# One queue reordered, one group packed two slots sooner, one eviction ahead of the first scores, 24 filler matmuls: four small moves in a fused attention and feed-forward layer

## The chip, the cores and the metric

The kernel runs on one core of one Trainium2 chip. The metric is device time in microseconds (us) of one execution; three runs are timed and their median is taken. Lower is better. TensorE (PE) does the matmuls, VectorE (DVE), ScalarE (ACT) and GpSimd (POOL) the elementwise work, and SyncE (SP) issues most of the DMAs.

## What is computed

One transformer layer on x of shape (2, 2048, 512): windowed attention with 16 heads, then a feed-forward part with ternary weights, each between two layer norms and with a residual.

```python
x = x + _layernorm(_L0_attn_ref(_layernorm(x), W_qkv, W_out, b_out))
x = x + _layernorm(_L0_ffn_ref(_layernorm(x), W_up, W_gate, W_down))
# attention: rotary q and k, window of 128 keys back, softmax, times v, times W_out, plus b_out
# feed-forward: scale = mean(|w|); wq = clip(round(w/scale), -1, 1) * scale
#               (silu(x @ wu.T) * (x @ wg.T)) @ wd.T, hidden width 2048
```

## The kernel before

The 4096 tokens are cut into 8 **tiles** of 512. The 16 heads are 4 **groups** of 4 heads. The attention of a tile is 32 **units** (4 groups x 4 token blocks x 2 pairs of heads), and the whole program is one loop over **slots** s, one per unit, that all five engines run in step: `i, u = divmod(s, 32)` gives tile and unit. In slot s TensorE turns the probabilities of unit s-1 (`transpose_probs`, L1517, in the first 58 slots only), computes the scores of unit s+2 (`score`, L1505 to L1509), does a piece of projection work from a table (`FIRST_FILLER`, `FILLER`, `LATER_FILLER`: Q, K and Y at L1566 and L1576, V at L1557), the weighted values of unit s-3 (L1541), and from slot 58 on one feed-forward product (`ff_work`, L1629) and two or four down products (L1647). After the last attention unit only the feed-forward is left.

**How q and k reach the scores.** The projection of a group (tile 0: groups 2 and 3 in its own slots, groups 0 and 1 ahead of the loop in `PREPARED`) leaves PSUM in `empty` on DVE: a product with the cosine (L1224) and a shuffle (L1225). GpSimd multiplies by the sine (L857) and adds (L863, `rot`), ScalarE rounds to f16 (`rotated_high`, L1035, `split`), GpSimd makes the low word (`low`, L882, `r_lo_done`). SP then **spills** `split` to DRAM (`spill_q` L646, `spill_k` L659) and, when that has landed, **packs** it into `Qp` and `Kp`, four DMAs each (`pack_q` L572, `pack_k` L577). The first score of a group waits for all eight. Which slot spills and packs which group stands in the table `moves` (group 3: slots 16, 17, 18, 19), with another table, `later`, from tile 2 on.

**What else SP carries, in order.** SP's queue is in order, and a wait of one entry holds up all behind it. In each slot it issues: the turned planes, the turned probabilities from slot 58 (`turn`, L632), weight pieces for the sums of |w| (`load_for_sum`, L568, into `room`), the moves above, tables, weight pieces to be made ternary (`load_for_cut`, L615), and then `turn_hidden_input` (L625), which turns the normalised feed-forward input `xs` into `xT`. A half tile (256 tokens) has two of those, five and two slots ahead of its first feed-forward product, so for the first one in slots 53 and 56; the product at slot 58 waits for both.

**The start.** TensorE computes the layer-norm transposes and Q, K, V of group 0 and Q, K of group 1 of tile 0, with short runs of matmuls on a constant between them (`keep_busy`, `WARM_UP`, L1595), then `score(0)` and `score(1)`. DVE evicts those jobs in the order of `PREPARED`, but puts `logits(0)` and `logits(1)` (L1288) ahead of the last, K of group 1. ScalarE has the rounding of that K behind `exp(0)` and `exp(1)` in slot 0, ahead of its part of the weight sums (L1124).

Of the kernel before, what the change touches and what calls it, by code (L numbers as in the profile page):

```python
# [46 lines left out]
HT = 2  # L47
HALVES = 2 * NM
# [17 lines left out]
FEWER_PROBS = 60  # L66
T_BY_DMA, OT_BY_DMA = 3, 1
U16 = mybir.dt.uint16
WARM_UP = [14, 0, 4, 2, 3]
ROUNDER = 1.5 * 2.0 ** 23  # L70


# [146 lines left out]
PREPARED = [(kind, idx, 0) for kind, idx in BEFORE]  # L219
# [30 lines left out]
def ff_first_slot(half):  # L250
    return FF_FIRST + 2 * PAIRS * half
# [37 lines left out]
def layer(nc, x, w_qkv, w_out, b_out, w_up, w_gate, w_down, cos_t, sin_t, bands, ident_in, out):  # L289
    with ExitStack() as ctx:  # L290
# [296 lines left out]
        def _(sp):  # L587
# [29 lines left out]
            def turn_hidden_input(n):  # L617

                half, t = divmod(n, HT)
                sp.wait_ge(xs_lo_done, n + 1)  # L620
                at_least(sp, gate_done, (half - 1) * PAIRS)
                if half == 1:
                    homed = [m for m in range(3 * PIECES) if cut_home(m) == 2]
                    sp.wait_ge(cut_done, 2 * (homed[-1] + 1))
                sp.dma_start_transpose(out=xT[:, half % 2, t], in_=xs[:].rearrange("p s k -> p (s k)")  # L625
                                       ).then_inc(ff_turned[t], 16)

            def turn(U):

                at_least(sp, av_done, U + 1 - TURNED)  # L630
                sp.wait_ge(p_lo_done, U + 1)
                sp.dma_start_transpose(out=turned[:, U % TURNED],  # L632
                                       in_=parts[:, U % PARTS].rearrange("p s k -> p (s k)")
                                       ).then_inc(p_turned[U % TURNED], 16)
# [42 lines left out]
            def load_tables(tile):  # L677
# [5 lines left out]
            moves = {0: [(spill_k, 1, 0)], 1: [(pack_k, 1, 0)],  # L683
                     2: [(carry_k, 0, 0)], 4: [(spill_q, 2, 0)], 5: [(pack_q, 2, 0), (carry_v, 0, 0)],
                     6: [(spill_k, 2, 0)], 8: [(pack_k, 2, 0)],
                     10: [(carry_k, 1, 0)], 13: [(carry_v, 1, 0)],
                     16: [(spill_q, 3, 0)], 17: [(pack_q, 3, 0)], 18: [(spill_k, 3, 0)], 19: [(pack_k, 3, 0)],
                     20: [(carry_k, 2, 0)], 21: [(carry_v, 2, 0)],
                     24: [(spill_q, 0, 1)], 25: [(spill_k, 0, 1), (pack_q, 0, 1)], 26: [(pack_k, 0, 1)],
                     27: [(carry_k, 3, 0)], 29: [(carry_v, 3, 0)],  # L690
                     30: [(spill_q, 1, 1)], 31: [(pack_q, 1, 1)]}

            later = {16: [], 10: [(spill_q, 3, 0)], 15: [(pack_q, 3, 0)], 17: [(spill_k, 3, 0)], 18: [(pack_k, 3, 0)],
                     19: [], 30: [(spill_q, 1, 1)]}
            later[10] += moves[10]
# [32 lines left out]
            for s in range(END):  # L728
                i, u = divmod(s, UNITS)
                for job in planes_at(s - 1, SPLIT_X, SPLIT_O):  # L730
                    turn_planes(job)
                if BY_PE <= s < ALL_UNITS:
                    turn(s)
                for m in range(AHEAD, 3 * PIECES):
                    if s == load_slot(m):
                        load_for_sum(sp, m)
                for move, g, ahead in later[u] if i >= 2 and u in later else moves.get(u, ()):
                    if i + ahead < NM and s >= 2:
                        move(i + ahead, g)
                if s == 10:  # L740
                    sp.dma_start(bias_bc[:], b_out.rearrange("(a n) -> a n", a=1).to_broadcast([P, D])
                                 ).then_inc(bias_in, 16)
                    sp.dma_start(Wo[:], w_out.rearrange("(c p) n -> p c n", p=P)).then_inc(wo_in, 16)
                if u == 19 and i + 1 < NM:
                    load_tables(i + 1)
                for m in range(3 * PIECES):
                    if s == cut_load_slot(m):
                        load_for_cut(m)
                for half in range(HALVES):
                    for t in range(HT):  # L750
                        if s == ff_first_slot(half) - 5 + 3 * t:
                            turn_hidden_input(half * HT + t)
                first_load = 22 if i else 27
                if first_load <= u < first_load + TT and i + 2 < NM:
                    load_x(i + 2, u - first_load)
                if u in (2, 14) and 1 <= i <= NM:
                    for t in range(HT):
                        load_x1(i - 1, (0 if u == 2 else HT) + t)
                for half in range(HALVES):
                    for t in range(HT):  # L760
                        if s == ff_first_slot(half) + 2 * (PAIRS + DOWN_LAG) + t + 3:
                            store(half * HT + t)
# [438 lines left out]
        def _(dve):  # L1201
# [234 lines left out]
            dve.wait_ge(tables_scaled, 2)  # L1436
            for job in PREPARED[TT + 2:-1]:
                empty(job)
            dve.wait_ge(band_in, 32)
            logits(0)  # L1440
            logits(1)
            empty(PREPARED[-1])

            for s in range(END):
                i, u = divmod(s, UNITS)
# [43 lines left out]
        def _(pe):  # L1489
            def score(U):  # L1490

                i, u = divmod(U, UNITS)
                g, t, pair = u // STEPS, u // 2 % TT, u % 2
                if u % STEPS == 0:

                    n = i * NG + g
                    pe.wait_ge(q_packed, 64 * (n + 1))
                    pe.wait_ge(k_packed, 64 * (n + 1))
                at_least(pe, logit_done, U - 1)
                for a in range(2):  # L1500
                    head = 2 * pair + a
                    q = Qp[:, g % 2, head, t * P:(t + 1) * P]
                    at = a * 2 * P
                    if t == 0:
                        pe.matmul(S_ps[U % 2][:, at:at + P], q, Kc[:, 4 * g + head, :], start=True, stop=True)  # L1505
                        e = pe.matmul(S_ps[U % 2][:, at + P:at + 2 * P], q, Kp[:, g % 2, head, 0:P],  # L1506
                                      start=True, stop=True)
                    else:
                        e = pe.matmul(S_ps[U % 2][:, at:at + 2 * P], q, Kp[:, g % 2, head, (t - 1) * P:(t + 1) * P],  # L1509
                                      start=True, stop=True)  # L1510
                e.then_inc(score_done, 1)
# [81 lines left out]
            def keep_busy(count):  # L1593
                for _ in range(count):
                    pe.matmul(O_ps[:, 0:P], ones, ones, start=True, stop=True)  # L1595
# [61 lines left out]
            for kind, g, tile in PREPARED:  # L1657
                whole = () if kind == "T" else (0, 1, 2, 3)
                fill(kind, g, tile, whole)
                if kind == "T":  # L1660
                    keep_busy(WARM_UP[g + 1])
            score(0)
            score(1)

# [69 lines left out]
```

## Time and profile before

| | before |
|---|---|
| three runs | 1332.03, 1332.74, 1336.45 us (median 1332.74) |
| the profiled execution | 1331.47 us |
| its span, first to last instruction | 1329.3 us |
| mean granted TensorE clock | 0.993 |
| busy: PE, DVE, ACT, POOL | 1290.9, 940.9, 795.7, 709.4 us |

The span is what the trace shows instruction by instruction; 2.2 us of the profiled execution lie around it. Times in rows count from the span's start. The chain that ended last (followed back from the last instruction) is TensorE for 87% of the span. f32 matmuls show as two records for each matmul in the program.

### The profile page before, as it was taken

The page shows a single profiled execution, that of the slowest core. Times are in us where ns is not written, and L with a number is a line of the kernel's source. Part 1 is how long each engine was busy: PE and PEld are TensorE (multiplying, and loading weights), DVE is VectorE, ACT ScalarE, POOL GpSimd, SP SyncE. Part 2 cuts the span into 40 slices and gives each one's busy share as a digit, 9 for nine tenths or more (in the row PEclk, how much of TensorE's full clock was granted, in tenths as well). Part 3 has the DMA queues.
Part 4 walks back from the last instruction along what each step waited for, and adds up shares of the span by engine and source line. Part 5 has one row for each costly group of instructions (what it writes and reads, how often), then busy time and mean ns, then how long its engine had stood idle before and what let it go on. Part 6 is the DMA issues. An engine that isn't in the chain of part 4 may idle for free.

```text
span 1329.3 us, 28328 instructions
## 1 busy us (share of the span) xinstructions
PE 1290.9 (97%) x9948; PEld 907.8 (68%) x9948; DVE 940.9 (71%) x2421; ACT 795.7 (60%) x1468; POOL 709.4 (53%) x959
## 2 busy tenths in 40 slices
PE   8879998999999999999999999999999999999997
PEld 5566765767677676777677676777667777666775
DVE  6777986776778767886778767787778767634333
ACT  3797786666666665657566566656656566533332
POOL 3356686745655556555456456555465463425432
PEclk9899998999999999999999999999999999999999
DMA  7996766966587577876678756876768746610000
GB/s 231 291 290 219 226 180 160 199 127 133 130 171 171 109 162 138 163 152 125 137 150 171 137 124 140 175 159 116 150 121 170 135 97 123 126 35 25 25 17 32
DMA packets 397276, 190.75 MB, mean 143 GB/s; under 512 B 318800, under 2 KB 372432, under 8 KB 397136
## 3 DMA queue, kind: packets, MB, share of 16 engines
q1 hardware_dynamic: 396272, 187.37, 63.7%
q8 instruction: 80, 1.31, 0.4%
q10 hardware_dynamic: 864, 1.57, 0.4%
q14 instruction: 60, 0.49, 0.1%
HBM read 84.48 MB, written 25.17 MB: 82 GB/s over the span
## 4 chain that ended last, share of the span: by engine, by line
PE 87%; DVE 4%; ACT 3%; DMA 2%; issue 2%; POOL 1%; SPq 1%; ACTq 0%; POOLq 0%; DVEq 0%
PE J L1629 29%; PE Y L1647 16%; PE J L1566 14%; PE J L1576 8%; PE J L1557 7%; PE S L1629 5%; PE O L1541 4%; PE S L1509 3%; PE Y L1517 1%; DVE prob L1288 1%; DMA W<-in_w_qkv 1%; DMA spill<-split 1%; ACT prob L1041 1%; DVE turned L1298 1%; PE S L1505 1%
## 5 line engine op out<-in xcount | busy, mean ns | idle before, releaser
L1647 PE MATMUL Y<-down_q,room 128*128 128x512 fp8e4 x1024 | 262.3, 379 | 0.6 <-DVE room L1356 0.6
L1566 PE MATMUL J<-xnT,W 128*128 128x512 f32 x512 | 245.4, 606 | 1.3 <-ACT xnT L1000 1.2
L1041 ACT ACTIVATE prob<-prob,peak 128x256 f32<-128x256 f32 x512 | 229.7, 498 | 16.5 <-DVE peak L1288 16.3
L1288 DVE CUSTOM_DVE_ANT_0 prob<-S,band,neg_score_scale 128x256 f32<-128x256 f32 x512 | 225.6, 478 | 14.3 <-PE S L1506 8.0
L1629 PE MATMUL J<-xT,up_q 128*128 128x256 f16 x1776 | 213.7, 274 | 3.6 <-DMA xT<-xs 3.6
L1629 PE MATMUL J<-xT,gate_q 128*128 128x256 f16 x1760 | 210.2, 273 | 4.1 <-DVE room L1342 4.1
L1094 ACT ACTIVATE room<-J,sig_scale 128x512 f32<-128x512 f32 x111 | 76.3, 687 | 220.4 <-PE J L1629 220.4
L1629 PEld LDWEIGHTS J<-xT,up_q 128*128 128x128 fp8e4 x1776 | 174.1, 98 | 48.2 <-issue 3.7
L1629 PEld LDWEIGHTS J<-xT,gate_q 128*128 128x128 fp8e4 x1760 | 171.3, 98 | 49.4 <-DVE room L1342 8.7
L1342 DVE SCALAR_TENSOR_TENSOR room<-room,J 128x512 f32<-128x512 f32 x111 | 76.3, 688 | 177.9 <-ACT room L1094 177.8
L891 POOL TENSOR_TENSOR o_n<-o_raw,rinv 128x128 f32<-128x128 f32 x128 | 54.2, 424 | 262.4 <-DVE rinv L1317 262.4
L903 POOL TENSOR_TENSOR room<-room 128x512 f16<-128x512 f32 x127 | 149.2, 1175 | 68.3 <-ACT room L1100 68.3
L1303 DVE SCALAR_TENSOR_TENSOR parts<-prob,parts 128x512 f16<-128x512 f32 x198 | 167.9, 848 | 1.2 <-ACT parts L1057 1.2
L1100 ACT ACTIVATE room<-room 128x512 f16<-128x512 f32 x128 | 79.9, 624 | 139.2 <-DVE room L1350 139.2
L857 POOL TENSOR_TENSOR swp<-swp,sinT 128x512 f32<-128x512 f32 x62 | 96.1, 1549 | 104.8 <-DVE swp L1225 104.8
L1541 PEld LDWEIGHTS O<-Vp,turned 128*128 128x128 f16 x1792 | 89.4, 97 | 90.3 <-issue 78.0
L1566 PEld LDWEIGHTS J<-xnT,W 128*128 128x128 f32 x512 | 89.7, 194 | 70.9 <-issue 68.3
L1647 PEld LDWEIGHTS Y<-down_q,room 128*128 128x128 f16 x1024 | 86.3, 97 | 67.7 <-issue 5.6
L1557 PE MATMUL J<-W,xnT 128*128 128x128 f32 x1024 | 128.4, 277 | 0.0
L1057 ACT ACTIVATE parts<-prob 128x512 f16<-128x512 f32 x198 | 122.3, 618 | 4.1 <-DMA turned<-parts 3.9
L1557 PEld LDWEIGHTS J<-W,xnT 128*128 128x128 f32 x1024 | 121.0, 192 | 4.2 <-issue 3.8
L1350 DVE SCALAR_TENSOR_TENSOR room<-J,room 128x512 f32<-128x512 f32 x110 | 75.9, 690 | 63.7 <-PE J L1629 37.9
(159 smaller groups left out, 2020.0 us busy)
## 6 DMA issues: line engine op xcount, KB each, us to landing
spill<-split SPq DMA_DIRECT2D x64, 256.0 KB, 2.7
Qp<-spill SPq DMA_DIRECT2D x127, 128.0 KB, 2.9
Kp<-spill SPq DMA_DIRECT2D x125, 128.0 KB, 3.0
x_in<-in_x SPq DMA_DIRECT2D x32, 256.0 KB, 3.4
X<-in_x SPq DMA_DIRECT2D x32, 256.0 KB, 3.7
out_x<-X SPq DMA_DIRECT2D x32, 256.0 KB, 3.3
Kc<-Kp SPq DMA_DIRECT2D x32, 128.0 KB, 3.3
room<-in_w_gate SPq DMA_DIRECT2D x8, 512.0 KB, 7.1
```

Of the source, the lines that this page charges most:

```text
L857: pool.tensor_tensor(swp[:], swp[:], sinT[:], ALU.mult).then_inc(sin_done, 1)
L903: pool.tensor_tensor(h[:, q % HELD, 1, :], hid[:, q % 2, :], h[:, q % HELD, 0, :], ALU.subtract).then_inc(h_lo_done, 1)
L1041: e = nc.scalar.activation(prob[:, prob_home(U), a, :], prob[:, prob_home(U), a, :], ACT.Exp, bias=peak[:, prob_home(U), a:a + 1], scale=-1.0)
L1057: nc.scalar.activation(parts[:, U % PARTS, 0, :], prob[:, prob_home(U)].rearrange("p h k -> p (h k)"), ACT.Copy, scale=P_SCALE).then_inc(p ...
L1288: e = nc.vector.tensor_tensor_reduce(out=prob[:, prob_home(U), a, :], in0=S_ps[U % 2][:, a * 2 * P:(a + 1) * 2 * P], in1=mask[:], scale=ne ...
L1303: nc.vector.scalar_tensor_tensor(parts[:, U % PARTS, 1, :], prob[:, prob_home(U)].rearrange("p h k -> p (h k)"), P_SCALE, parts[:, U % PAR ...
L1541: e = pe.matmul(dst, turned[:, U % TURNED, 4 * part + 2 * a + key_tile, :], v, start=(n == 0), stop=(n == 3))
L1557: e = pe.matmul(dst[:, t * P:(t + 1) * P], xnT[:, c, t * P:(t + 1) * P], W[:, 2, c, g * P:(g + 1) * P], start=(c == 0), stop=(c == DC - 1))
L1566: e = pe.matmul(dst[:], W[:, part, c, g * P:(g + 1) * P], xnT[:, c, :], start=(c == 0), stop=(c == DC - 1))
L1576: e = pe.matmul(dst[:], oT[:, c, g * P:(g + 1) * P], Wo[:, c, :], start=(c == 0), stop=(c == NG - 1))
L1629: e = pe.matmul(dst[:, a * HT * P:(a + 1) * HT * P], w[:, k, c * P:(c + 1) * P], xT[:, half % 2, :, part * DC + k, :], start=(k == 0 and p ...
L1647: e = pe.matmul(Y_ps[t][:], h[:, q % HELD, part, (a * HT + t) * P:(a * HT + t + 1) * P], down_q[:, 2 * pair + a, :], start=(pair == 0 and ...
```

## The change

Four edits:

1. In SP's slot, the loop that issues `turn_hidden_input` moves up, from behind the moves, the tables and `load_for_cut` to ahead of `load_for_sum` and the moves.
2. A table `first` for tile 0 spills and packs group 3 in slots 14, 15, 16, 17 in place of 16, 17, 18, 19.
3. DVE evicts the last prepared job (K of group 1) ahead of `logits(0)` and of the wait for the masks.
4. TensorE runs 24 more matmuls on the constant between the prepared jobs and `score(0)`.

```diff
-WARM_UP = [14, 0, 4, 2, 3]
+WARM_UP = [14, 0, 4, 2, 3, 24]
...
+            first = {14: [(spill_q, 3, 0)], 15: [(pack_q, 3, 0)], 16: [(spill_k, 3, 0)], 17: [(pack_k, 3, 0)],
+                     18: [], 19: []}
...
+                for half in range(HALVES):
+                    for t in range(HT):
+                        if s == ff_first_slot(half) - 5 + 3 * t:
+                            turn_hidden_input(half * HT + t)
                 for m in range(AHEAD, 3 * PIECES):
                     if s == load_slot(m):
                         load_for_sum(sp, m)
-                for move, g, ahead in later[u] if i >= 2 and u in later else moves.get(u, ()):
+                for move, g, ahead in first[u] if i == 0 and u in first else later[u] if i >= 2 and u in later else moves.get(u, ()):
...
-                for half in range(HALVES):
-                    for t in range(HT):
-                        if s == ff_first_slot(half) - 5 + 3 * t:
-                            turn_hidden_input(half * HT + t)
...
+            empty(PREPARED[-1])
             dve.wait_ge(band_in, 32)
             logits(0)
             logits(1)
-            empty(PREPARED[-1])
...
                     keep_busy(WARM_UP[g + 1])
+            keep_busy(WARM_UP[-1])
             score(0)
             score(1)
```

SP in slots 13 to 19 of tile 0, before (`Vc` is the carry of slot 13, `xT` and `X1` here are homes of weight pieces, `room` holds pieces to be summed; `spill` with `r_lo_done` and the `Qp` and `Kp` rows are group 3):

```order
L675 DMA Vc<-Vp 128x264 [waits av_done]
L615 DMA xT<-in_w_up 128x1024
L568 DMA room<-in_w_down 128x2x512 [waits abs_done] x2
L646 DMA spill<-split 128x2x512 [waits q_packed,r_lo_done]
L572 DMA Qp<-spill 32x4x512 [waits score_done,q_spilled]
L572 DMA Qp<-spill 32x4x512 x3
L568 DMA room<-in_w_down 128x2x512 [waits abs_done]
L659 DMA spill<-split 128x2x512 [waits k_packed,r_lo_done]
L615 DMA X1<-in_w_up 128x1024
L568 DMA room<-in_w_down 128x2x512 [waits abs_done]
L577 DMA Kp<-spill 32x4x512 [waits k_carried1,score_done,k_spilled]
L577 DMA Kp<-spill 32x4x512 x3
```

And with the change:

```order
L675 DMA Vc<-Vp 128x264 [waits av_done]
L646 DMA spill<-split 128x2x512 [waits q_packed,r_lo_done]
L615 DMA xT<-in_w_up 128x1024
L568 DMA room<-in_w_down 128x2x512 [waits abs_done]
L572 DMA Qp<-spill 32x4x512 [waits score_done,q_spilled]
L572 DMA Qp<-spill 32x4x512 x3
L568 DMA room<-in_w_down 128x2x512 [waits abs_done]
L659 DMA spill<-split 128x2x512 [waits k_packed,r_lo_done]
L577 DMA Kp<-spill 32x4x512 [waits k_carried1,score_done,k_spilled]
L577 DMA Kp<-spill 32x4x512 x3
L568 DMA room<-in_w_down 128x2x512 [waits abs_done]
```

The K packs of group 3 now stand ahead of two weight loads that they stood behind, and the Q spill ahead of three.

SP around slot 56, before (`spill` is group 0 of tile 2, the `L625` row the second half of the first feed-forward input):

```order
L615 DMA X1<-in_w_down 128x2x512 [waits cut_done]
L591 DMA x_in<-in_x 128x512 [waits job_full] x2
L646 DMA spill<-split 128x2x512 [waits q_packed,r_lo_done]
L615 DMA X1<-in_w_down 128x2x512 [waits cut_done]
L625 DMA_TRANSPOSE xT<-xs 128x8x128 [waits xs_lo_done]
L591 DMA x_in<-in_x 128x512 [waits job_full]
```

And with the change:

```order
L615 DMA X1<-in_w_down 128x2x512 [waits cut_done]
L591 DMA x_in<-in_x 128x512 [waits job_full] x2
L625 DMA_TRANSPOSE xT<-xs 128x8x128 [waits xs_lo_done]
L646 DMA spill<-split 128x2x512 [waits q_packed,r_lo_done]
L615 DMA X1<-in_w_down 128x2x512 [waits cut_done]
L591 DMA x_in<-in_x 128x512 [waits job_full]
```

The transposing DMA is now ahead of the spill and of one weight load.

## Rows read from the trace of the kernel before

**Rows 1.** Windows: length; PE, PEld, DVE, ACT, POOL busy; clock; DMA share; GB/s.
```profile
360.00:700.00 340.00, 340.00 (x2670) 238.94 (x2669) 258.11 (x659) 208.46 (x384) 192.25 (x246) 1.00 0.73 148
```
**Rows 2.** TensorE's waits up to 215 us: total, times, longest.
```profile
PE O L1541 <- DVE o_raw L1312: 9.2, 11, 1.4
```
**Rows 3.** Timeline of TensorE around group 3's first score: start, length, [idle before].
```profile
94.39 2.81 PE L1566 MATMUL J<-xnT,W 128*128 128x512 f32 x6 [0.25 <-ACT xnT L1000]
...
100.61 0.22 PE L1505 MATMUL S<-Kc,Qp 128*128 128x128 f16 x1 [2.69 <-issue]
...
100.83 4.49 PE L1566 MATMUL J<-xnT,W 128*128 128x512 f32 x6
```
**Rows 4.** Windows, TensorE alone: length, busy (count), clock, DMA share, GB/s.
```profile
101.00:104.00 3.00, 3.00 (x5) 0.63 1.08 363
```
**Rows 5.** Timeline of SP's issues, group 3 of tile 0.
```profile
82.68 0.71 SPq L646 DMA_DIRECT2D spill<-split  x1
88.03 1.75 SPq L572 DMA_DIRECT2D Qp<-spill  x4
...
90.36 0.41 SPq L659 DMA_DIRECT2D spill<-split  x1
...
94.98 1.75 SPq L577 DMA_DIRECT2D Kp<-spill  x4
```
**Rows 6.** Timeline of POOL, the low words of group 3's Q and K.
```profile
73.15 1.16 POOL L882 TENSOR_TENSOR split<-rot,split 128x512 f16<-128x512 f32 x1
...
82.18 1.17 POOL L882 TENSOR_TENSOR split<-rot,split 128x512 f16<-128x512 f32 x1
```
**Rows 7.** Timeline of ScalarE around group 3's first score.
```profile
101.96 0.91 ACT L1041 ACTIVATE prob<-prob,peak 128x256 f32<-128x256 f32 x2 [1.37 <-DVE peak L1288]
106.06 0.60 ACT L1050 ACTIVATE turned<-Y 128x512 f16<-128x512 f32 x1 [3.20 <-PE Y L1517]
```
**Rows 8.** Windows, as rows 1.
```profile
80.00:100.00 20.00, 14.14 (x136) 11.38 (x134) 13.22 (x42) 20.00 (x43) 7.54 (x12) 1.00 0.90 282
```
**Rows 9.** Timeline of SP around slot 56.
```profile
206.88 0.38 SPq L646 DMA_DIRECT2D spill<-split  x1
...
207.82 1.23 SPq L625 DMA_TRANSPOSE xT<-xs  x1
```
**Rows 10.** Timeline of DVE, second half of the first feed-forward input.
```profile
202.50 1.42 DVE L1336 SCALAR_TENSOR_TENSOR xs<-xf,xs 128x512 f16<-128x512 f32 x1
```
**Rows 11.** Timeline of TensorE around the first feed-forward product.
```profile
212.51 3.57 PE L1629 MATMUL J<-xT,up_q 128*128 128x256 f16 x16 [3.64 <-DMA xT<-xs]
...
216.30 3.49 PE L1566 MATMUL J<-xnT,W 128*128 128x512 f32 x6
...
219.88 1.91 PE L1629 MATMUL J<-xT,gate_q 128*128 128x256 f16 x16
```
**Rows 12.** Timeline of TensorE at the start.
```profile
11.43 0.83 PE L1595 MATMUL O<-xf 128*128 128x128 f32 x6
...
22.88 7.03 PE L1566 MATMUL J<-xnT,W 128*128 128x512 f32 x16
32.99 0.22 PE L1505 MATMUL S<-Kc,Qp 128*128 128x128 f16 x1 [3.07 <-DMA Kp<-spill]
...
34.88 3.62 PE L1566 MATMUL J<-xnT,W 128*128 128x512 f32 x4
```
**Rows 13.** Timeline of POOL, the sum for Q of group 1.
```profile
29.64 1.26 POOL L863 TENSOR_TENSOR rot<-rot,swp 128x512 f32<-128x512 f32 x1
```
**Rows 14.** Timeline of ScalarE, the rounding of K of group 1.
```profile
39.28 0.63 ACT L1035 ACTIVATE split<-rot 128x512 f16<-128x512 f32 x1 [3.11 <-POOL rot L863]
```
**Rows 15.** Windows, TensorE alone, as rows 4.
```profile
38.00:40.00 2.00, 2.00 (x8) 0.50 1.05 405
```
**Rows 16.** Timeline of SP in a later tile, K packs of group 2.
```profile
591.21 1.95 SPq L577 DMA_DIRECT2D Kp<-spill  x4
```
**Rows 17.** Timeline of TensorE, the first score of that group.
```profile
615.45 0.22 PE L1505 MATMUL S<-Kc,Qp 128*128 128x128 f16 x1
```

## The prediction

> **What bounds the kernel now.** I read the windows first, because a share over the whole span hides stages. From 360 to 700 us TensorE is busy for all 340 of 340 us at the full clock (1.00, which is 2.4 GHz) [rows 1]. Nothing in the change takes work from TensorE, so that stretch cannot get shorter. What can be gained lies where TensorE waits, and nearly all of that is ahead of 215 us. The list of waits up to there shows eleven short ones for the reduction of the weighted values, 9.2 us together, none over 1.4 [rows 2]; the change doesn't touch them. Three long ones are left, and the edits act at those places: 3.07 us before the first score [rows 12], 2.69 us before group 3's first score [rows 3], 3.64 us before the first feed-forward product [rows 11].
>
> Each of the three costs more than its length, which the rows behind it show. After the 2.69 us the six records of L1566 take 4.49 us, where the same six took 2.81 just ahead [rows 3], and the granted clock is 0.63 on average in that stretch, so partly the lower level, 1.2 GHz [rows 4]. After the 3.64 us the up product takes 3.57 where the gate product takes 1.91, and six records of L1566 take 3.49 [rows 11]. After the 3.07 us four records take 3.62 [rows 12], and the clock is 0.50 at 38 to 40 us [rows 15].
>
> **Edit 1, the hidden input ahead of the spill.** The data are ready when DVE ends L1336, at 202.50 + 1.42 = 203.92 [rows 10]. SP issues the transposing DMA at 207.82, because it stands behind the spill of Q, which waits for its low word and goes out at 206.88 [rows 9]. TensorE starts at 212.51, so issue to use is 4.69 us [rows 9, 11]. Now it goes out at 203.92 and is there by 208.61. TensorE was ready at 212.51 - 3.64 = 208.87: the wait goes, with 0.26 us to spare. What comes back: 3.64 us of wait, 3.57 - 1.91 = 1.66 us of the up product at the lower clock, 3.49 - 2.81 = 0.68 us of L1566 [rows 3, 11], **6.0 us** together. The lower bound is 3.6 (the clock falls all the same), the upper 6.0. What is late next would be the gate product, which needs DVE's product of the up result; the fill of some 2.8 us between them covers ACT and DVE passes of 0.7 us each. The spill loses nothing: it waits until 206.88 either way, and the transposing DMA takes 1.23 us of SP ahead of that.
>
> The same reorder acts in the 12 later halves that overlap attention: an issue of 1.23 us goes ahead of whatever moves its slot has. I cost that at nothing, since the K packs of a later group, in a slot that has a hidden input, go out at 591.21, and the first score that needs them is at 615.45 [rows 16, 17]. Less their issue of 1.95 and some 4 us of landing, 18 us of cover are left for 1.23 us.
>
> **Edit 2, group 3 two slots sooner.** Q's low word ends at 73.15 + 1.16 = 74.31, K's at 82.18 + 1.17 = 83.35 [rows 6]. So the Q spill can go out from 74.3 on, not at 82.68 [rows 5]. The K spill goes out at 83.4 in place of 90.36. Spill to pack took 88.03 - 82.68 = 5.35 and 94.98 - 90.36 = 4.62 us [rows 5], so the K packs go out at about 88.7, 6.2 us sooner than 94.98. TensorE got its first score at 100.61, so with the same landing the packs are there at 94.4; it wants them at 100.61 - 2.69 = 97.92 [rows 3]. The wait goes with 3.5 us to spare. Back come 2.69 us and 4.49 - 2.81 = 1.68 us of clock, 4.37 us. ScalarE must give the same, as it is busy for all of 80 to 100 us [rows 8]; it idles for 1.37 + 3.20 = 4.57 us around the wait [rows 7], so it can. I take off 0.4 us for a short wait of the kind in [rows 2] that comes up behind it: **4.0 us**, between 2.7 and 4.6. What is held up: the weight loads that were ahead of the spills now stand behind them, in a stretch where the DMA engines are nearly full. Their pieces are summed or rounded several slots after they are loaded, and the packs leave the queue before 91 us rather than 97.
>
> **Edits 3 and 4, the start.** Without the filler, edit 3 alone would do this: K of group 1 can be evicted once GpSimd has added Q's, at 29.64 + 1.26 = 30.90 [rows 13]. GpSimd first makes Q's low word, some 1.2 us [rows 6], then multiplies and adds, 1.26 each, so K's sum is ready by 35.5 at the latest, and ScalarE, idle for 3.11 us ahead of 39.28 [rows 14], rounds at 36.2: 3.1 us sooner.
>
> The filler takes part of that back. Six records of it took 0.83 us [rows 12]; less 0.28 for the last to drain, 0.11 each. 24 matmuls are 48 records, 5.3 us. They start when the prepared jobs end, near 29.8 (22.88 + 7.03, less the drain) [rows 12], and end at 35.0. The score could start at 32.99. So the first score, the logits and the exponentials are 2.0 us later, and ScalarE rounds K at 38.2, 1.1 us sooner than 39.28. TensorE gets more back: sixteen records in 7.03 us are 0.44 each, so the four that took 3.62, until 38.5, take 1.8, and the 1.5 us from there to 40 take half [rows 15]. That is 2.6 us against 2.0. So both chains come out of the start 0.6 to 1.1 us earlier. The upper end is 3.1 us (edit 3 whole). The lower is -2.0 (the late score is never made good).
>
> I take **0.5 us**. The DMA engines are at 1.05 of their share at 38 to 40 us [rows 15], and what follows waits for weight pieces that they bring. The Trainium skill ("DMA: Bandwidth & Descriptors", "Queues, rings and completion order") says that an engine's queue is one ring on each DMA engine, and that descriptors are consumed in ring order. By that rule a spill issued 1 us earlier behind the same bytes lands no earlier, and the term is 0 rather than 1.0; the full share in the row agrees with a filled ring, but no row shows the landing of a spill moved alone.
>
> **The sum.** 6.0 + 4.0 + 0.5 = 10.5 us. Against the profiled execution, 1331.47 - 10.5 = 1321.0; its span would be 1318.8. The median shown is 1.27 above the profiled execution, so for a median of runs I say 1332.74 - 10.5 = **1322.2 us**.
>
> **The rivals.**
>
> *One of the two large waits is filled by another (chance 0.22).* For: TensorE's readiness for the up product leaves the transposing DMA only 0.26 us; ScalarE is full from 80 to 100 us [rows 8], and any late weight piece stops it. A stall that remains in part keeps its clock cost too. Edit 1 failing leaves 4.5 us of gain, 1328.2; edit 2 failing leaves 6.5, 1326.2. Against: the margins worked out above.
>
> *The start gives its upper end (0.08).* If the spills land as soon as they are issued, and ScalarE is the chain all the way, edit 3 brings up to 3.1 us: 1332.74 - 13.1 = 1319.6, and a little under with edit 2 at its upper end.
>
> *The stalls only move (0.08).* The pieces of ternary weight, the loads and the packs are the same bytes. If the DMA engines bound the first 200 us, TensorE would wait elsewhere, and the time stays at 1329 to 1336. For: share 1.05 and 1.08 [rows 4, 15]. Against: over 80 to 100 us the share is 0.90 [rows 8], so the stretch that gets the spills has room in it.
>
> *Slower than before (0.03).* One mechanism: the hidden input ahead of the packs in every later half. If a pack were already the last thing that a score waits for, each of the 12 later halves would lose 1.23 us, 14.8 us in all: 1332.74 + 14.8 - 10.5 = 1337.0. It decides from the point where the 18 us of cover [rows 16, 17] is under 1.23. I see nothing near that.
>
> *The changed order isn't what it says.* It is: the rows of both programs show both moves.
>
> **How the numbers follow.** The forecast has 0.59. Its own range is 1320 to 1325. To hold 8 in 10 the range goes down to 1318.0 (start and edit 2 at their upper ends) and up to 1328.0, the two cases in which one large wait remains. A difference of 0.3%, 4.0 us, is about what measurements of this kernel can tell from none. All of the forecast, the upper end of the start and most of the first rival are faster by more than that: 0.59 + 0.08 + 0.22 = 0.89. Within it 0.08, slower 0.03.
>
> **What the changed profile would show.** Edit 1: the transposing DMA issued some 3 us ahead of the Q spill, no wait of L1629 for `xT`, and 1.9 us for the first up product. Edit 2: K packs of group 3 issued six us or so ahead of the score, which has no wait before it; clock 1.00 from there to the end of the tile. Edits 3 and 4: 48 records of filler ending near 35 us, the first score then, clock 1.00 from 34 to 41 us, and K's rounding near 38.2. From 360 us on, the same busy share and the same rows, only earlier. The prediction is wrong if L1629 still waits for `xT`, if ScalarE shows new waits for `room`, or if the stretch behind 360 us grows any idle time.

## The result and the profile after

| | us |
|---|---|
| before, median of 6 runs | 1333.09 (1332.03 to 1336.45) |
| after, median of 6 runs | 1328.94 (1327.53 to 1331.63) |
| ratio, 95% interval | 0.9974 [0.9963, 0.9986] |
| profiled execution after, its span, its clock | 1331.63, 1329.5, 0.992 |

About 4 us faster, where 10.5 were forecast, and outside the range. The profiled execution is the slowest of its six; the spans of the others are 1325.4 to 1327.4. So the rows are read for where waits are, and the medians for what they cost.

Windows of after, with the columns of [rows 1]:
```profile
360.00:700.00 340.00, 340.00 (x2669) 238.94 (x2667) 258.00 (x659) 208.30 (x383) 191.91 (x245) 1.00 0.72 148
76.00:86.00 10.00, 9.96 (x101) 9.83 (x102) 6.89 (x23) 8.94 (x20) 7.67 (x10) 0.83 1.00 379
80.00:100.00 20.00, 17.24 (x178) 14.75 (x178) 14.03 (x47) 19.64 (x41) 7.05 (x12) 1.00 0.83 260
220.00:230.00 10.00, 8.07 (x57) 5.33 (x57) 6.10 (x17) 8.11 (x15) 8.18 (x8) 0.84 0.96 214
110.00:120.00 10.00, 8.20 (x41) 5.36 (x42) 7.26 (x24) 8.51 (x18) 6.44 (x8) 0.66 0.26 84
```
Three of the same stretches before:
```profile
76.00:86.00 10.00, 8.79 (x102) 8.42 (x102) 7.59 (x25) 9.28 (x19) 7.30 (x11) 1.00 1.03 386
220.00:230.00 10.00, 9.12 (x79) 6.67 (x76) 7.13 (x19) 6.33 (x12) 7.39 (x7) 1.00 0.64 137
110.00:120.00 10.00, 9.60 (x62) 5.64 (x63) 9.34 (x32) 10.00 (x22) 8.07 (x10) 1.00 0.36 111
```
The middle is untouched, as forecast. TensorE is busier from 80 to 100 us than in [rows 8], but the two later stretches now have more idle time and a mean clock between its two levels, where it was 1.00.

**Group 3.** SP's issues of after, then TensorE, then DVE (start, length, [idle before]); the first two answer to [rows 5] and [rows 3], and the last row is DVE's same product before:
```profile
76.44 0.42 SPq L646 DMA_DIRECT2D spill<-split  x1
...
85.70 2.39 SPq L572 DMA_DIRECT2D Qp<-spill  x4
...
88.67 0.41 SPq L659 DMA_DIRECT2D spill<-split  x1
94.00 1.75 SPq L577 DMA_DIRECT2D Kp<-spill  x4
...
97.77 0.57 SPq L681 DMA_DIRECT2D sinT<-in_sin_t  x1
```
```profile
96.97 2.81 PE L1568 MATMUL J<-xnT,W 128*128 128x512 f32 x6 [0.25 <-ACT xnT L1002]
...
100.33 0.22 PE L1507 MATMUL S<-Kc,Qp 128*128 128x128 f16 x1
...
100.55 2.79 PE L1568 MATMUL J<-xnT,W 128*128 128x512 f32 x6
...
107.90 0.40 PE L1543 MATMUL O<-Vp,turned 128*128 128x66 f16 x8 [1.85 <-DVE o_raw L1314]
...
111.80 1.09 PE L1519 MATMUL Y<-ident,prob 128*128 128x128 f32 x4 [2.57 <-DVE turned L1300]
```
```profile
105.51 0.69 DVE L1226 TENSOR_TENSOR rot<-J,cosT 128x512 f32<-128x512 f32 x1 [3.52 <-issue]
```
```profile
101.96 0.69 DVE L1224 TENSOR_TENSOR rot<-J,cosT 128x512 f32<-128x512 f32 x1
```
The wait ahead of the score is gone and the six records run at 2.79, as forecast. But 5 us on, DVE stands for 3.52 us. Its product needs the second tile's rotary tables; the sine table, issued at 97.77, took 7.7 us to land, so until 105.5. In the profile before it took 4.5 us from 97.25 and landed at 101.75. That is 1.14 us after the first score had started, but DVE was busy with that score's logits until 101.92, so nobody waited for it: the late packs had covered it. Edit 2 itself made the tables later. Before, they followed the K packs at once (the packs' issue ends at 96.73, the tables start at 96.83); now three weight loads of 512 KB (issued at 95.80, 96.27 and 96.79) stand between them. So the packs passed three loads, where two were counted ahead of the prediction. TensorE pays 1.85 and 2.57 us, then runs at 1.09 where 0.63 was usual. And the Q spill took 9.26 us from its issue to the packs' (76.44 to 85.70), not 5.35. SP's queue is in order, so the K spill behind it went out at 88.67, not 83.4, and the K packs 1 us sooner than before, not 6.2.

**The hidden input.** SP, TensorE and ScalarE of after, to set beside [rows 9] and [rows 11]:
```profile
207.88 1.24 SPq L625 DMA_TRANSPOSE xT<-xs  x1
210.80 0.38 SPq L646 DMA_DIRECT2D spill<-split  x1
...
216.77 1.25 SPq L632 DMA_TRANSPOSE turned<-parts  x1
```
```profile
212.63 1.91 PE L1631 MATMUL J<-xT,up_q 128*128 128x256 f16 x16
...
217.41 1.91 PE L1631 MATMUL J<-xT,gate_q 128*128 128x256 f16 x16
...
226.65 3.43 PE L1631 MATMUL J<-xT,gate_q 128*128 128x256 f16 x16 [1.68 <-DVE room L1344]
```
```profile
221.89 0.63 ACT L1059 ACTIVATE parts<-prob 128x512 f16<-128x512 f32 x1 [3.90 <-DMA turned<-parts]
```
The first up product waits for nothing and takes 1.91, exactly the forecast. The next transposing DMA on this queue, that of the probabilities, takes 5.0 us to land, and ScalarE waits 3.90 us to reuse their buffer. Its sigmoid (L1096), which comes behind that in the program, starts at 225.21, DVE's product at 225.91, and the second gate product at 226.65. It gets a wait of 1.68 us and takes 3.43 where 1.91 is usual: the wait and the lower clock that edit 1 had removed from the first up product. This transfer was no faster before:
```profile
213.16 1.25 SPq L632 DMA_TRANSPOSE turned<-parts  x1
```
```profile
228.08 1.92 PE L1629 MATMUL J<-xT,gate_q 128*128 128x256 f16 x16 [0.65 <-DVE room L1342]
```
Issued at 213.16 it took 5.4 us, but TensorE's own wait and lower clock held everything else back, ScalarE did not wait, and the second gate product waited 0.65 us.

**The start.** TensorE of after, for [rows 12]:
```profile
29.61 5.52 PE L1597 MATMUL O<-xf 128*128 128x128 f32 x48
34.97 0.22 PE L1507 MATMUL S<-Kc,Qp 128*128 128x128 f16 x1
```
48 records ending at 35, the score 2.0 us later: as forecast. The second K of group 1 is rounded at 38.07 (forecast 38.2), yet its packs go out at 45.83, before at 45.87. ScalarE's sum over weights that comes next waits for its piece, first before and then after:
```profile
53.13 1.06 ACT L1124 ACTIVATE room<-room 128x1024 f32<-128x1024 f32 x1 [2.00 <-DMA room<-in_w_up]
```
```profile
54.57 1.06 ACT L1126 ACTIVATE room<-room 128x1024 f32<-128x1024 f32 x1 [4.68 <-DMA room<-in_w_up]
```
ScalarE is ready 1.2 us sooner (49.89 against 51.13) and starts 1.4 us later. TensorE waits 3.10 us behind it, ahead of 58.21, where it waited 0.97 ahead of 56.77. A new wait for `room` was one of the prediction's own signs of being wrong; this one was there before and more than doubled.

### The profile page after: what moved, and what is told of

The parts are those of the page before. It is cut to its first block, busy times and chain, and to the rows that moved or that the text cites. A ratio compares the mean times of both kernels' runs of the same rounds, so it can differ in the third digit from the quotient of the medians.

```text
span 1329.5 us, 28424 instructions
## 1 busy us (share of the span) xinstructions
PE 1295.6 (97%) x9996; PEld 914.3 (69%) x9996; DVE 940.9 (71%) x2421; ACT 796.2 (60%) x1468; POOL 708.0 (53%) x959
## 4 chain that ended last, share of the span: by engine, by line
PE 86%; DVE 4%; DMA 4%; issue 2%; POOL 2%; ACT 2%; SPq 1%; POOLq 0%; DVEq 0%; ACTq 0%
PE J L1631 28%; PE Y L1649 16%; PE J L1568 13%; PE J L1578 8%; PE J L1559 7%; PE S L1631 5%; PE O L1543 4%; PE S L1511 3%; DMA spill<-split 2%; PE Y L1519 1%; DMA W<-in_w_qkv 1%; DVE swp L1227 0%; DVE prob L1290 0%; POOL swp L859 0%; PE S L1507 0%
## 5 line engine op out<-in xcount | busy, mean ns | idle before, releaser
L1568 PE MATMUL J<-xnT,W 128*128 128x512 f32 x512 | 243.8, 602 | 1.3 <-ACT xnT L1002 1.2
L1096 ACT ACTIVATE room<-J,sig_scale 128x512 f32<-128x512 f32 x111 | 76.2, 687 | 214.7 <-PE J L1631 214.7
L1568 PEld LDWEIGHTS J<-xnT,W 128*128 128x128 f32 x512 | 89.0, 192 | 70.1 <-issue 67.4
```

The costliest lines, as they stand in the source:

```text
L1568: e = pe.matmul(dst[:], W[:, part, c, g * P:(g + 1) * P], xnT[:, c, :], start=(c == 0), stop=(c == DC - 1))
```

## The experiments

All in rounds against the kernel before on the same chip. An interval is about ±0.0014, 1.9 us, so a single difference under 2 us is weak.

**The edits apart.** `e1_input_first` is edit 1 alone:
```diff
+                for half in range(HALVES):
+                    for t in range(HT):
+                        if s == ff_first_slot(half) - 5 + 3 * t:
+                            turn_hidden_input(half * HT + t)
                 for m in range(AHEAD, 3 * PIECES):
```


> Edit 1 alone (the hidden input ahead of the spill). The theory now held: the wait of L1629 for xT and the slow clock behind it go (6.0 us), but the turned probabilities of the first slots behind 58 land late in a full queue, ScalarE's rounding waits for them, and the second gate product waits and loses clock: 2 to 3 us are given back, so 3 to 4 us faster than before, 1329 to 1330. Rival (the prediction's sum): 6.0 us faster, 1327, no new wait of a gate product over 1 us.

Measured: 1329.11 us, 0.9974 [0.9961, 0.9988]: 3.5 us of the forecast 6.0, as the theory has it, and the gate wait of after is there (1.62 us, and a clock of 0.83 from 220 to 230 us).

`e2_pack_sooner` is edit 2 alone:
```diff
+            first = {14: [(spill_q, 3, 0)], 15: [(pack_q, 3, 0)], 16: [(spill_k, 3, 0)], 17: [(pack_k, 3, 0)],
+                     18: [], 19: []}
```


> Edit 2 alone (group 3 packed two slots sooner). Theory: the 2.69 us before group 3's first score go, but DVE's first product with tile 1's cosine then waits for the table loads, which land near 101 to 102 us or later; of the 4.4 us 0 to 2 are kept: 1331 to 1333. Rival (the prediction's term): 4.0 us faster, 1329, no wait of DVE's L1224 for a table.

Measured: 1333.74 us, 1.0005 [0.9994, 1.0016]: nothing, just above the theory's 1331 to 1333. Its DVE, and TensorE's wait for the hidden input, which edit 2 leaves as it was:
```profile
105.97 0.69 DVE L1226 TENSOR_TENSOR rot<-J,cosT 128x512 f32<-128x512 f32 x1 [4.13 <-PE J L1568]
```
```profile
216.20 3.57 PE L1631 MATMUL J<-xT,up_q 128*128 128x256 f16 x16 [3.78 <-DMA xT<-xs]
```
DVE's row names TensorE's product, which was done at about 103.2 (100.39 + 2.79); the table, issued at 97.98, landed 7.9 us later, at 105.9. An engine named that had long been done is the sign to look for a DMA.

`e12_no_start` has both:

> Edits 1 and 2, the start as before. Theory: the start edits of the change cost about 2 us, so this is 1 to 3 us faster than the whole change: 1326 to 1328. Rival (prediction): the start edits gain 0.5 us, so this is 0.5 us slower than the whole change, with the first sum over weights that waits for a piece at the same place either way.

Measured: 1327.40 us, 0.9961 [0.9947, 0.9975], so 5.2 us faster, half of the 10.0 forecast for the two.

`e34_start_only` has the two edits at the start:
```diff
+            empty(PREPARED[-1])
             dve.wait_ge(band_in, 32)
...
+            keep_busy(WARM_UP[-1])
             score(0)
```


> Edits 3 and 4 alone (eviction and 24 filler matmuls). Theory: K of group 1 is spilled 1 us sooner and lands no sooner, ScalarE's wait for room (2.00 us before) grows to 4 to 5, and the time is 1 to 3 us longer: 1334 to 1336. Rival (prediction): 0.5 us faster, between 3.1 faster and 2.0 slower; ScalarE's wait for room not over 3.

Measured: 1337.03 us, 1.0042 [1.0026, 1.0057]: slower by 4.5 us by the medians, 5.6 by the ratio, which is more than the theory's 1 to 3. ScalarE's wait for `room` is 3.34 us, not 4 to 5. Step by step, edit 1 gives 3.5, edit 2 on top 1.7, the start on top of both -1.5 (1327.40 to 1328.94). These steps add up by construction, and the intervals of edit 1, of edits 1 and 2 and of after overlap, so 1.7 and -1.5 are each weak alone; that the start costs is clear from this run, whose interval lies above 1.

**The start split.** `e3_evict_only` has the first of those two hunks:

> The second K of group 1 evicted ahead of the first logits, alone; nothing for TensorE to do before the first score. With the filler (both start edits) the time was 5.6 us over the kernel before. Theory A (the eviction costs: it delays both first logits by about one eviction, 2 us, and the K spill that it makes earlier lands no earlier in a full set of DMA engines): 1 to 3 us over the kernel before. Theory B (the filler is what costs, the eviction is free or gains the 1.7 us of the earlier K spill): 0 to 2 us under the kernel before.

Measured: 1332.33 us, 0.9996 [0.9981, 1.0012]. Its issues on SP:
```profile
38.44 0.40 SPq L659 DMA_DIRECT2D spill<-split  x1
40.01 1.80 SPq L572 DMA_DIRECT2D Qp<-spill  x4
45.96 1.73 SPq L577 DMA_DIRECT2D Kp<-spill  x4
```
ScalarE rounds K at 36.40 (forecast 36.2), and the spill goes out 2.9 us sooner than with edit 1 alone, which has the start of before (41.29, packs at 46.04). The packs gain 0.1. So the extra microseconds are spent in the queue. ScalarE's sum over weights starts at 53.58 behind a wait of 4.44 us, where before it started at 53.13 behind 2.00: what edit 3 brought to ScalarE ended there. Theory A's cost did not come; the result lies at the upper edge of theory B's range.

`e4_filler_only` has the second hunk:

> Twenty-four filler products ahead of the first score, alone. Theory A (the eviction carries the cost of the two start edits): within 1 us of the kernel before, since the filler ends at about the time at which the first score's K arrives. Theory B (the filler costs: it ends after the K has come, or moves what follows into a fuller stretch of the DMA engines): 2 to 5 us over the kernel before.

Measured: 1335.38 us, 1.0021 [1.0006, 1.0035], so 2.8 slower: theory B. Its first score starts at 34.79 in place of 32.99 and its K is rounded at 41.09 in place of 39.28, so the 1.8 us go down the chain as they are. `filler14_only` has 14 in place of 24:

> Edit 4 alone with 14 in place of 24 fillers. Theory (overshoot is the cost): the 2.8 us that 24 fillers cost are gone; within 1 us of the kernel before. Rival (any filler costs, by a clock that falls later in a costlier place or by the weight loads that it adds): 2 to 3 us over the kernel before, as with 24.

Measured: 1333.85 us, 1.0016 [1.0004, 1.0028]: 1.8 slower, between the two, and nearer the rival. Why even fitting fillers gain nothing is in TensorE's and ScalarE's rows of this kernel:
```profile
34.03 0.22 PE L1505 MATMUL S<-Kc,Qp 128*128 128x128 f16 x1 [1.28 <-DMA Kp<-spill]
...
37.53 0.60 PE L1517 MATMUL Y<-ident,prob 128*128 128x128 f32 x4
...
44.14 0.63 PE L1517 MATMUL Y<-ident,prob 128*128 128x128 f32 x4 [2.56 <-DVE turned L1298]
```
```profile
40.33 0.63 ACT L1035 ACTIVATE split<-rot 128x512 f16<-128x512 f32 x1 [3.11 <-POOL rot L863]
```
The same rows of edit 1 alone, without a filler:
```profile
33.10 0.22 PE L1505 MATMUL S<-Kc,Qp 128*128 128x128 f16 x1 [3.04 <-DMA Kp<-spill]
...
38.02 0.87 PE L1517 MATMUL Y<-ident,prob 128*128 128x128 f32 x4
...
43.21 0.63 PE L1517 MATMUL Y<-ident,prob 128*128 128x128 f32 x4 [0.87 <-DVE turned L1298]
```
```profile
39.39 0.63 ACT L1035 ACTIVATE split<-rot 128x512 f16<-128x512 f32 x1 [3.11 <-POOL rot L863]
```
ScalarE's rounding follows the first score by 6.30 us with the filler and 6.29 without, through DVE and POOL; at the next meeting TensorE, held at the full clock and done with its products 0.8 us sooner, waits 2.56 in place of 0.87. The clock bought idle time. The score was 0.9 us later here though the filler had ended, since K's packs landed later; that one is no more than a single execution. These rows show no gain, but no loss either: why 14 fillers cost 1.8 us here, and nothing further down, is open.

**Moving what is late next.** `e12_tables_early` is edits 1 and 2 with the tables ahead of group 3's Q packs:
```diff
+                if s == TABLES_FIRST:
+                    load_tables(1)
...
-                if u == 19 and i + 1 < NM:
+                if u == 19 and 1 <= i and i + 1 < NM:
                     load_tables(i + 1)
```
TABLES_FIRST is 15.

> Edits 1 and 2, and the two rotary tables of the second tile issued in slot 15, ahead of group 3's Q packs, in place of slot 19 behind the K packs. Theory (edit 2's gain went to the wait for these tables): the DVE's wait in front of the second tile's cosine product (4.1 us with edit 2 alone, 1.3 us with edits 1 and 2) goes, as do the TensorE waits behind it at about 109 to 112 us (2.4 us), and the time is 1.5 to 3 us under edits 1 and 2 alone (1327.4 us), so 1324.5 to 1326. Rival (the queue order does not matter, the probabilities' transposes and the other loads fill whatever is freed): within 1 us of 1327.4.

Measured: 1325.96 us, 0.9958 [0.9941, 0.9974], 1.4 under edits 1 and 2, at the edge of the range and weak alone. The place is as the theory has it: the tables go out at 76.94, and DVE's product waits for nothing:
```profile
100.95 0.69 DVE L1229 TENSOR_TENSOR rot<-J,cosT 128x512 f32<-128x512 f32 x1
```

`edit2_tables_early` is edit 2 alone with the same move:

> Edit 2 alone with the second tile's tables in slot 15. Edit 2 alone gave 0 of a forecast 4.0 us. Theory (the tables, not the packs, are what lands last once the packs are sooner): the DVE's wait in front of the cosine product at about 106 us falls from 4.1 us under 2, and the gain is 2 to 4 us, so 1328.5 to 1330.5. Rival (the gain is lost ahead of 100 us, in the Q spill's 9 us and the attention wait at 76 us, and behind it in the waits for the turned probabilities at 107 us): within 1.3 us of the kernel before.

Measured: 1330.09 us, 0.9977 [0.9965, 0.999]: 2.4 faster where edit 2 alone gives 0, and the two intervals don't touch. The theory held.

`e12_x_later` is edits 1 and 2 with the input rows of tile 3 loaded six slots later:
```diff
-                first_load = 22 if i else 27
+                first_load = (27, 28)[i] if i < 2 else 22
```


> Edits 1 and 2, and the four loads of the input rows of tile 3 issued in slots 64 to 67 in place of 58 to 61, so that 1 MB leaves the queue in the stretch where the hidden input and the probabilities are turned. Theory (edit 1's gain of 6 us shrank because the probabilities' transposes, issued in that full stretch, landed late, and ScalarE and the gate products waited for them): the ScalarE wait of 3.8 to 4.3 us for the turned probabilities at about 218 us falls under 1 us, the gate products' wait of 1.6 to 2.1 us and their half clock go, and the time is 2 to 3 us under edits 1 and 2 alone, so 1324.5 to 1325.5. Rival (the transposes are late for another reason, such as the hidden input's own transpose or the weight loads): within 1 us of 1327.4.

The code moves them from slots 54 to 57 to slots 60 to 63; the expectations here name slots that are four too high.

Measured: 1327.37 us, 0.9965 [0.9952, 0.9977]: by the time the rival. `edit1_x_later`:

> Edit 1 alone with the input rows of tile 3 issued in slots 64 to 67. Edit 1 alone gave 3.5 us of a forecast 6.0. Theory (the missing 2.5 us are the turned probabilities that land late in the full stretch, which leave ScalarE and the gate products waiting, at half the clock): ScalarE's wait for them falls from 3.8 us by about 1 us, the gate products run in 1.9 us in place of 2.9, and the gain is 4.5 to 6 us, so 1326.5 to 1328.0 against a before of 1332.5. Rival (the rest is lost elsewhere): 1328.5 to 1329.5, as without the move.

Measured: 1328.79 us, 0.9965 [0.995, 0.9979], and again the rival by the time. The rows of `e12_x_later` say otherwise:
```profile
218.67 0.63 ACT L1059 ACTIVATE parts<-prob 128x512 f16<-128x512 f32 x1 [3.08 <-DMA turned<-parts]
```
```profile
223.44 1.92 PE L1631 MATMUL J<-xT,gate_q 128*128 128x256 f16 x16 [0.87 <-DVE room L1344]
```
ScalarE's wait is 3.08 us in place of 4.30 without the move, the gate product's 0.87 in place of 2.08, and it takes 1.92 in place of 3.37. Both waits fell by 1.2 us, and with edit 1 alone both fell by 0.53 (3.84 to 3.31, 1.62 to 1.09): the gate product waits for what ScalarE waits for. ScalarE's did not fall under 1 us. The table below shows what the stretch gains; why the medians show 0.0, 0.3 and (on top of the tables) 2.0 us of it is not settled, and the intervals are as wide as the differences.

`both_loads_moved` has both moves:

> Edits 1 and 2 with the second tile's rotary tables in slot 15 and the input rows of tile 3 in slots 64 to 67. Theory (each of edits 1 and 2 handed its gain to one late transfer: the tables behind the packs, the turned probabilities in the full stretch): both waits are gone in one run, the waits in 100 to 115 us and in 205 to 230 us that were read before are under 1.6 us each, and the time is 3 to 5 us under edits 1 and 2 alone (1327.4 us), so 1322.5 to 1324.5. Rival (the first 240 us are bound by the DMA engines, whatever the order): no less than with the tables alone, 1325.5 to 1326.5.

Measured: 1323.91 us, 0.9936 [0.9921, 0.9952], 8.1 us under the kernel before and, with an interval clear of it, under the change (0.9974 [0.9963, 0.9986]). Its waits by ScalarE and TensorE where after had 3.90 and 1.68:
```profile
216.30 0.63 ACT L1062 ACTIVATE parts<-prob 128x512 f16<-128x512 f32 x1 [3.28 <-DMA turned<-parts]
```
```profile
221.06 1.92 PE L1634 MATMUL J<-xT,gate_q 128*128 128x256 f16 x16 [1.06 <-DVE room L1347]
```
The gate product is back at 1.92, but ScalarE's wait only shrank: 1 MB of input rows is not all that the transposed probabilities queue behind. And at 107.20 TensorE still waits 2.71 us, where under 1.6 was expected. The tables are there; now POOL, which waits 5.34 us at 101.67 for a piece of weights (`X`), passes its rotation on late, and DVE at 105.14 waits 2.66 for it. The sum is right, the places are not clean.

`both_loads_x_start` also puts the four loads of tile 1's input rows behind the K packs of group 1:
```diff
-            for t in range(TT):
-                load_x(1, t)
...
             pack_k(0, 1)
+            for t in range(TT):
+                load_x(1, t)
```


> The same as the first of these, with the four loads of tile 1's input rows issued behind the K packs of group 1 in place of ahead of its K spill (1 MB that leaves the queue between 34 and 46 us). Theory (the start too is ruled by what stands ahead in the queue): the K spill lands 1 to 3 us sooner, the wait at the attention products at about 57 us (0.9 to 1.4 us) and ScalarE's wait for its weights at 53 us shift, and the time is 0.5 to 2 us under the first of these. Rival (the loads are needed by the layer norm and weight sums behind, so that their delay takes it back): within 0.7 us, or slower.

Measured: 1325.92 us, 0.9949 [0.9933, 0.9965]: 2 us slower, the rival, though the intervals overlap. Its issues, and ScalarE's wait behind them, show both halves of it:
```profile
41.56 0.38 SPq L660 DMA_DIRECT2D spill<-split  x1
...
43.93 1.86 SPq L578 DMA_DIRECT2D Kp<-spill  x4
```
```profile
55.30 1.06 ACT L1129 ACTIVATE room<-room 128x1024 f32<-128x1024 f32 x1 [3.78 <-DMA room<-in_w_up]
```
With 1 MB less ahead of it the spill took 2.4 us up to the packs, where `both_loads_moved` took 4.6 (41.02 to 45.63). The weight pieces, now behind that 1 MB, made ScalarE wait 3.78 us where it waited 1.55. Queue order decides who waits, and here it decided wrongly.

`both_loads_filler14` puts 14 fillers on top of `both_loads_moved`:

> The same with fourteen fillers in place of the twenty-four of edit 4, which end at about the time at which the first score's K packs land (32.9 us) in place of 2 us after it. Theory (edit 4's 24 fillers cost because they overshoot the wait by 1.8 us; filling only the wait keeps the clock up for nothing): first score at 32.5 to 33.5 us, clock 1.00 from 35 to 40 us, and the time 0 to 1.5 us under the same kernel without fillers. Rival (the higher clock ahead is handed to the next DMA landing, since every stretch up to 60 us waits for one): within 0.7 us of it.

Measured: 1323.92 us, 0.994 [0.9924, 0.9956]: the rival, nothing gained by a clock of 1.00 from 35 to 40 us, where it was 0.50. `after_both_loads` is the whole change with both moves:

> The whole change, all four edits, with both loads moved. Without the two edits at the start this is 1323.9 us. Theory (24 fillers end 1.8 us after the K packs have landed, and the next wait, for the rotated group on POOL and then ScalarE, does not move forward by the clock that they keep up): 1 to 3 us over it, so 1325 to 1327. Rival (the start's cost was itself a matter of the full queue behind it, and goes with the two loads): within 0.7 us of 1323.9.

Measured: 1325.74 us, 0.9944 [0.9926, 0.9963]: 1.8 over `both_loads_moved`, as the start cost 1.5 ahead of them, and here too the two intervals overlap.

**The time in two parts.** Every kernel has the six records of L1566 (at 190.59 us before; L1568 or L1571 where lines are added) just ahead of the first feed-forward stretch. Their start is the first part, the span less it the rest:

| kernel | first | rest |
|---|---|---|
| before | 190.6 | 1138.7 |
| edit 2; with tables moved | 194.1; 189.9 | 1139.2; 1138.3 |
| edits 3; 4; 3 and 4 | 190.6; 191.7; 200.2 | 1139.5; 1139.3; 1139.3 |
| 14 fillers | 195.5 | 1136.6 |
| edit 1; edits 1, 2; all four | 193.5; 190.6; 194.5 | 1135.0; 1135.2; 1135.0 |
| edits 1, 2, tables moved | 188.4 | 1133.2 |
| edit 1, x later; edits 1, 2, x later | 194.6; 192.1 | 1132.7; 1132.6 |
| both loads moved; with 14 fillers; with x at the start later | 189.5; 190.2; 192.1 | 1132.8; 1132.4; 1132.8 |
| all four, both loads moved | 189.3 | 1132.4 |

The rest repeats within 1.2 us without edit 1 (14 fillers apart) and within 0.4 where x is later. Edit 1 is worth 3.5 to 3.7 there, and 5.9 to 6.3 wherever x is later. But x need not be later for most of that: with edits 1, 2 and the tables moved it is 5.5, and there the second gate product waits 1.53 us and still takes 1.92. What the rest follows is that product: it took 2.92 to 3.43 in the three kernels at 3.5 to 3.7, and 1.92 in the seven at 5.5 to 6.3. After has 1.03 us more of its wait than before and 1.51 more of its length, 2.5 together, and its rest is 2.2 to 2.6 longer than where x is later. So the forecast 6.0 is what the stretch holds, and the gap is the gate product's wait and its clock. The first part does not repeat: before, edit 1, and edit 1 with x later run the same code up to there and read 190.6, 193.5 and 194.6. So one profile can't price a start edit; the 200.2 of edits 3 and 4 comes from an execution 4.7 us above its median (1341.71 against 1337.03).

## Why the prediction was wrong

*Edit 1, "what comes back ... 6.0 us together".* The mechanism was right: no wait for `xT`, an up product of 1.91, and even the clock's term. The up product at 1.91 behind a wait of 3.71 us in `filler14_only`, with a rest shorter by 2.1 us, is near the 2.34 us (1.66 + 0.68) given to the clock. What failed is "what is late next": it named the gate product, covered by ACT and DVE passes, and did not look at what ScalarE itself waits for. That was the turned probabilities' DMA, which landed 5.4 us after its issue in the profile before too. Size: 3.5 for 6.0.

*Edit 2, "the packs are there at 94.4 ... with 3.5 us to spare".* Two steps failed. The spill's 5.35 us was carried over to another place, where it took 9.2, so most of the lead was gone at once. And the search for what else lands at that time stopped at the packs: the tables, behind them in the same queue, landed 1.14 us after the score's start (101.75 against 100.61) in the profile before. The prediction asked of the weight loads that change place only when their own pieces are used, not what stands behind them; the tables did. Size: 0 alone, 1.7 on top of edit 1, for 4.0; with the tables moved 2.4 alone and 3.2 on top of edit 1 (1329.11 to 1325.96).

*Edits 3 and 4, "TensorE gets more back ... 2.6 us against 2.0".* The times were right to 0.2 us (filler end, score, K's rounding). The step that failed is that TensorE's own gain counts: the chain ran score, DVE, POOL, ScalarE, and ScalarE's 3.11 us wait [rows 14], which I had used for edit 3, says so. And what edit 3 gives ScalarE is taken back by its wait for a weight piece, 4.44 us with edit 3 alone and 4.68 in after for 2.00 before. Size: -1.5 to -1.8 on top of the rest and -4.5 to -5.6 alone, for +0.5. Why the start alone costs more than edits 3 (0) and 4 (-2.8) do is open; its profile shows 7.04 us ahead of group 3's score, and no run isolates that.

*The twelve later halves, costed at nothing:* this held. From 360 us on TensorE waits 4.0 us in all after and 4.1 before.

On the landing of a spill the rule of the Trainium skill that the prediction weighed ("DMA: Bandwidth & Descriptors", "Queues, rings and completion order": one ring on each DMA engine, consumed in ring order) is borne out: spills issued at 38.44, 39.95, 41.29 and 42.98 (edit 3, after, edit 1, edit 4) had their packs follow at 45.96, 45.83, 46.04 and 46.12. In the kernel with 14 fillers they followed at 47.41, but there the loads ahead of the spill went out about 1 us later too (33.91 against 32.87). By that rule edit 3's term is 0 rather than 1.0; the packs' issue agrees, while the time, 0.2 us faster with an interval of about 2 us to either side, can't tell the two apart. The same rule, put to the tables and to the probabilities, would have asked what stands ahead of each of them; there the prediction did not use it.

*The first rival, at 0.22,* let one of the two large waits be refilled. Both were, in part, by other transfers, and with the start at -1.5 that passes the 1328.0 at which its range ends. *"The stalls only move", at 0.08,* with 1329 to 1336, is the nearest to 1328.94, and fits the half that was missed. Its counter-argument, a share of 0.90 from 80 to 100 us [rows 8], came from a window that begins 4 us after the spill does. From 76 to 86 us, where it now runs, the share was 1.03 before and is 1.00 after.

## What to carry to other kernels

When a wait is removed, list everything that lands between its start and its end, on every engine; what was hidden by it bounds the gain, and a table or a buffer's reuse counts like data. Carry a transfer's time to another place only with the bytes that stand ahead of it there. Before giving an engine a higher clock, ask whether its next wait is for another engine's chain: if so the clock buys idle time.

## What the runs showed of the hardware

- The landing time of one size in one queue was far from fixed: a 256 KB table took 4.5 us before and 7.7 after at nearly the same time of issue (97.25, 97.77), and 9.9 at 77.31 with edits 1 and 2 and early tables; a 256 KB spill took 2.37 to 9.26 up to its packs' issue. What is ahead of it counts: with 1 MB of input rows taken from ahead of it, the K spill of group 1 took 2.4 in place of 4.6.
- The same transposing DMA of the probabilities took 5.4 us before and 5.0 after; nobody waited for it before, and ScalarE waited 3.90 us after.
- The stretch ahead of 190 us read 190.6 to 194.6 in executions of the same code, while the stretch behind it repeated within 0.4 us over six kernels with edit 1 and x later.
- A wait of 3.71 us ahead of the up product left it at 1.91 us (14 fillers), and one of 3.64 at 3.57 [rows 11]. So the price of such a wait was 3.7 or 6.0. It is the same with shorter ones: the gate product behind 1.53 us took 1.92 (edits 1, 2 and the tables moved), and behind 1.62 it took 2.92 (edit 1).
